# Weighting each attention step in two halves of 256 query columns, with later ring jobs

**Profile.** The page is one execution under the profiler, slowest core; times in us unless marked ns, Lnnn a source line. Parts: engine busy times, 40 slices in busy tenths (PEclk is TensorE's granted clock), DMA queues, the critical chain, the costliest instruction groups (busy, mean ns, idle before and its releaser), DMA issues. The chain is left out here.

```text
span 1046.4 us, 15198 instructions; the slowest of 8 cores (1029.6 to 1046.4 us)
## 1 busy us (share of the span) xinstructions
PE 812.8 (78%) x4275; PEld 386.7 (37%) x4275; DVE 466.3 (45%) x819; ACT 448.6 (43%) x892; POOL 175.5 (17%) x241
## 2 busy tenths in 40 slices
PE   5547888789998764968787778757359899887998
PEld 3313322222222432445544434545112222114898
DVE  2145667676630343624253254222588776104411
ACT  2402334567788312326425425411005677872121
POOL 3311012212121013400050051011100010112200
PEclk8756567899999985767788898888657999999999
DMA  7669302811000065000000000005790015402400
GB/s 138 134 129 129 57 29 62 112 37 41 28 14 12 3 188 167 0 4 2 3 0 3 4 1 3 3 3 80 131 117 11 4 12 166 174 12 62 121 1 11
DMA packets 65981, 57.77 MB, mean 55 GB/s; under 512 B 26513, under 2 KB 56846, under 8 KB 65902
## 3 DMA queue, kind: packets, MB, share of 16 engines
q1 hardware_dynamic: 65902, 56.80, 26.0%
HBM read 45.19 MB, written 8.41 MB: 51 GB/s over the span
## 5 line engine op out<-in xcount | busy, mean ns | idle before, releaser
L736 ACT ACTIVATE first_prob<-first_ps 128x512 f32<-128x512 f32 (+4 forms) x272 | 143.1, 562 | 98.1 <-PE first_ps L831 53.4
L751 DVE TENSOR_REDUCE first_mx<-first_ps 128x2 f32<-128x802 f32 (+5 forms) x160 | 147.5, 953 | 84.6 <-PE first_ps L805 51.4
L751 DVE TENSOR_REDUCE last_mx<-last_ps 128x2 f32<-128x802 f32 (+1 forms) x128 | 119.3, 984 | 40.7 <-PE last_ps L805 40.7
L736 ACT ACTIVATE last_prob<-last_ps 128x512 f32<-128x512 f32 (+1 forms) x208 | 115.4, 598 | 50.2 <-PE last_ps L828 49.7
L828 PE MATMUL last_ps<-last_late_qpack,last_late_kpack 112*128 112x512 bf16 (+1 forms) x208 | 74.2, 397 | 9.2 <-ACT last_prob L736 7.6
L828 PE MATMUL first_ps<-first_cross_qpack,first_cross_kpack 112*128 112x512 bf16 (+1 forms) x208 | 74.8, 395 | 6.1 <-ACT first_prob L736 5.7
L1632 PE MATMUL local_ps<-local_hnT,local_w 128*128 128x256 f32 (+1 forms) x192 | 56.2, 450 | 23.9 <-ACT local_gel L1388 23.1
L805 PE MATMUL last_ps<-last_late_kpack,last_late_qpack 48*128 48x401 bf16 (+1 forms) x256 | 52.5, 405 | 24.8 <-DVE last_mx L751 21.9
L805 PE MATMUL first_ps<-first_cross_kpack,first_cross_qpack 48*128 48x401 bf16 (+1 forms) x256 | 48.6, 385 | 19.1 <-DVE first_beside_rest L241 7.4
L1614 PE MATMUL local_ps<-local_wqkv,local_hT 128*128 128x512 f32 x96 | 54.3, 708 | 10.0 <-DVE local_by_cos L1462 5.0
L843 PE MATMUL first_ps<-first_prob,first_cross_vals 128*17 128x512 f32 (+1 forms) x416 | 55.6, 606 | 1.9 <-ACT first_sums L723 1.7
(11 more groups left out here) (294 smaller groups left out, 1218.3 us busy)
## 6 DMA issues: line engine op xcount, KB each, us to landing
tail_w<-in_L_ffn_W SPq DMA_DIRECT2D x8, 1024.0 KB, 8.0
first_cross_kpack<-cross_kspill SPq DMA_DIRECT2D x24, 200.1 KB, 10.5
last_late_kpack<-late_kspill SPq DMA_DIRECT2D x24, 200.1 KB, 10.7
moe_w<-in_L_ffn_W SPq DMA_DIRECT2D x8, 512.0 KB, 8.3
local_wqkv<-in_L_ffn_wqkv SPq DMA_DIRECT2D x2, 1536.0 KB, 8.8
local_w<-in_L_ffn_w SPq DMA_DIRECT2D x2, 1364.0 KB
late_kspill<-first_beside_parts SPq DMA_DIRECT2D x6, 300.8 KB, 4.5
first_rden<-first_den_spill SPq DMA_DIRECT2D x28, 64.0 KB, 2.0
```

Source lines behind the costliest of these rows:

```text
L736: nc.scalar.activation(prob[0:rows, i % PROBS, q0:T], ps[0:rows, SCORE_BANK + i % S2_RING, q0:T], ACT.Exp, scale=SCALE).then_inc(exp_done, 1)
L751: nc.vector.tensor_reduce(mx[:, n % MAXES, two:two + NT + 1:NT, ch], jobs.two_banks(job)[:, :, 0:it.score_columns(qt, ch)[1]], AX_X, ALU.m ...
```

**Old kernel.**

| what | value |
|---|---|
| median of the runs | 1041.09 us (1039.09 to 1108.99) |
| profiled execution: its time / span of the slowest core | 1047.94 us / 1046.4 us |
| spans of the eight cores | 1029.6 to 1046.4 us |
| TensorE matmul busy | 812.8 us (78%) |
| VectorE busy | 466.3 us (45%) |
| ScalarE busy | 448.6 us (43%) |
| GpSimd busy | 175.5 us (17%) |

**Computes.**

```python
x = x + L0_xattn(layernorm(x), ctx)   # causal self attention + cross attention, 16 heads of 16
x = x + L0_ffn(layernorm(x))          # two layers of local attention and a gated FFN
x = x + L1_xattn(layernorm(x), ctx)   # cross attention, 16 heads of 16
x = x + L1_ffn(layernorm(x))          # top-2 of 8 experts
# x: (4, 512, 256), ctx: (4, 1601, 128), f32
# each attention, for 512 queries and 512 (causal) or 1601 keys:
y = softmax(q @ k.T / 4) @ v          # per head; y is then projected and added to x
```

**Change tried.**

`weigh` is called twice for a step: for query columns 0 to 255 behind the second score and for 256 to 511 behind the third, in place of once for all 512 behind the second. In the causal attention a half without columns is left out. The semaphore for a finished weighting is raised behind the second half. There are 11 weight tiles instead of 10. The jobs of a step that stood behind the third score (the middle third of the list) now stand behind the fourth.

```diff
@@ -51,7 +51,8 @@
 EARLY_LOOKS = 12
 OWN_BANKS = [0, 1, 2, 3]
 LAG = 2
-PROBS = 10
+PROBS = 11
+WEIGH_HALF = T // 2
 SPLIT_RING, PREP_RING = 4, 8
 WARM_UP = 12
 KEY_CHUNK = 401
@@ -831,19 +832,21 @@
                     ins = nc.tensor.matmul(out[:, q0:q0 + P], k["identb"][:], k["q_from_k"][:], start=False, stop=True)
                 ins.then_inc(s2_mm, 1)
 
-            def weigh(s):
+            def weigh(s, half):
                 n, kt = steps[s]
                 it, g = groups[n]
                 rows = it.ktiles[kt][1]
-                q0 = first_query(n, kt)
+                q0 = max(first_query(n, kt), half * WEIGH_HALF)
+                q1 = (half + 1) * WEIGH_HALF
                 pe.wait_ge(exp_done, HG * (s + 1))
                 if kt == 0 and n:
                     pe.wait_ge(sums_out, n)
-                for j in range(HG):
-                    ins = nc.tensor.matmul(ps[32 * j:32 * j + D + 1, AV_BANK, q0:T], it.vals[0:rows, kt, g * HG + j, :],
-                                           prob[0:rows, (HG * s + j) % PROBS, q0:T], start=(kt == 0), stop=(kt == it.KT - 1),
-                                           skip_group_check=True)
-                ins.then_inc(av_mm, 1)
+                for j in range(HG if q0 < q1 else 0):
+                    ins = nc.tensor.matmul(ps[32 * j:32 * j + D + 1, AV_BANK, q0:q1], it.vals[0:rows, kt, g * HG + j, :],
+                                           prob[0:rows, (HG * s + j) % PROBS, q0:q1], start=(kt == 0 and half == 0),
+                                           stop=(kt == it.KT - 1), skip_group_check=True)
+                if half:
+                    ins.then_inc(av_mm, 1)
 
             def make(job):
                 if job[0] == "look":
@@ -877,16 +880,17 @@
             for s in range(STEPS):
 
                 between = [job for job, _ in through_ring(s)]
-                after = [(0, 2, 3)[i * 3 // len(between)] for i in range(len(between))]
+                after = [(0, 3, 3)[i * 3 // len(between)] for i in range(len(between))]
                 for m in range(HG):
                     score(s, m)
-                    if m == 1 and s >= LAG:
-                        weigh(s - LAG)
+                    if m in (1, 2) and s >= LAG:
+                        weigh(s - LAG, m - 1)
                     for job, when in zip(between, after):
                         if when == m:
                             make(job)
             for s in range(STEPS - LAG, STEPS):
-                weigh(s)
+                for half in range(2):
+                    weigh(s, half)
             pe.wait_ge(sums_out, NGR)
             nc.tensor.matmul(ps[:, SCORE_BANK, :], k["spread"][:], sums[:], start=True, stop=True).then_inc(spread_mm, 1)
             pe.wait_ge(setup["wo_in"], 16 * HG)
```

**Estimate beforehand.** In the attention stages, the look loop was to bind three-job steps, nearly full TensorE two-job steps, and ScalarE's exps no-job steps after the change. Terms +18 +3 +4 -6 = +19 us gave 1060 us, range 1044 to 1073.

**Effect.** Change in run time: +2.2%.

The changed kernel takes 1065.12 us against 1041.47 us: a ratio of 1.022, 95% interval 1.018 to 1.026. It is slower by 2.2%; the interval has 2% in it, so slower is clear and slower by over 2% is not. The profiled execution took 1066.38 us, its slowest core 1064.9 us (cores 1042.6 to 1064.9).

The account below looks back on a forecast made before the run.

Parts of the forecast that it names:

- steps with three jobs: Attention stages, about 40 steps: a loop through the looks binds, 3.50 us becoming about 3.95 us, +18 us in all.
- The 0.45 us: Growth forecast for each three-job step's loop: one more score, 0.33 us, and a second first weight load, 0.13 us.
- one more score in the loop: Three-job steps: the second look moves behind the fourth score, so one more score of 0.33 us lies in the loop.
- the second half's first weight load: Weighing of 0.98 us includes 0.13 us first load; if each half pays it, two halves take 1.11 us.
- Steps with two jobs: Attention stages, about 25 steps: TensorE nearly full at 2.85 us; the second load costs 0.13 us, +3 us in all.
- Steps without jobs: About 40 steps: undivided weighing starves ScalarE; in halves its four exps, 2.4 us, bind; 0.15 us less each, about -6 us.
- The self-attention: Its 16 steps: looks come in longer runs against two buffers, estimated +4 us; a 10 us loss would give 1066 us.
- The sum: Whole kernel: +18 +3 +4 -6 = +19 us, giving 1060 us; slower by over 2% had chance 0.45.

**Why the prediction was right, and where its parts were off.**

The forecast was 1060 us in a range of 1044 to 1073, no change within 2% but on the slow side, with 0.45 for slower by over 2%. Measured was 1065.1 us, slower by 2.2% (1.8 to 2.6%), just on the other side of the 2% that the forecast thought a little likelier not to be passed.

In what follows a score is one of the four 128 x 512 products of a step whose exp ScalarE takes, a weighing is the multiplication of a step's four exps by the values, and a look is a pair of matmuls whose result VectorE reduces to maxima. Looks are the jobs of a step and share a ring of two buffers.

**The main cause: the second look was moved behind the fourth score, in a loop that already set the pace.** With the jobs of a step put back to their old places and the halves left in, the kernel took 1041.3 us, that is all of the 24 us back. With the jobs moved and the weighing left whole it took 1054.1 us, about half of the loss; the other half needs the moved jobs and the halves together. In steps with three jobs TensorE's first look must wait until VectorE has reduced the second look of the step before. The period is the way of TensorE's program from the first to the second look, plus look, reduction and release, 1.59 us. The forecast said 3.50 us before and about 3.95 us after. The trace showed 3.50 and 3.95 us, the way between the looks growing from 1.91 to 2.36 us. Shortening the reductions by 0.41 us shortened this period by 0.41 us. That settles that the loop binds these steps, and not TensorE's total work.

**The 0.45 us was right in sum but not in its parts.** The forecast took 0.33 us for one more score in the loop and 0.13 us for the second half's first weight load. With the jobs moved and the weighing whole, the period was 3.72 us: the added score costs 0.22 us, since it directly follows another one. With the halves alone it was 3.63 us: 0.13 us. The last 0.10 us exists only in the combination, in which the second half stands between the third and the fourth score.

**The second half's weight load: right where a score stands between the halves, its size read from the wrong thing.** The forecast took 0.13 us from a row as the time of the weighing's first load. That row is the stretch of all eight recorded loads; one load took 0.09 to 0.10 us. That the halves cost just 0.13 us is therefore luck in the size. With both halves directly behind one another the weighing took 0.99 us, no more than the whole one, although it has twice as many products and loads, and the periods were those of before (3.51, 2.72 and 2.58 us). So not every half pays, only one that follows another kind of operation. The loads show the difference. In a row of three scores of the kernel before, the three loads take 0.33 us and the products start over 0.44 us, since the load of the second and of the third is recorded 0.22 us ahead of its product:

```profile
919.24 0.33 PEld L828 LDWEIGHTS last_ps<-last_late_qpack,last_late_kpack 112*128 112x128 bf16 x3 [0.85 <-issue]
919.24 0.82 PE L828 MATMUL last_ps<-last_late_qpack,last_late_kpack 112*128 112x512 bf16 x3
```

Behind a change of kind, from score to half and from half to score among them, it is recorded within 0.01 us of its own product's start. The Trainium skill, TensorE: Matmul & The Clock Gate, section Step-by-step: what each phase is for, says that the engine pulls a weight load ahead of a running product if their row groups do not conflict or if it goes to the background weight buffer. The trace agrees that loads are pulled ahead in a run of like operations (score after score 0.22 us), and shows that they are not where a score is followed by a look or a weighing, which takes 0.32 us; which of the two conditions fails there no run shows. A load of 0.09 to 0.10 us that is no longer hidden has the size of the 0.10 us, but no run separates it from any other price of the change.

**Steps with two jobs: the term was too small.** The forecast was that TensorE is nearly full, with 2.85 us of work, and loses the 0.13 us. The step took 2.72 us before and lost 0.23 us (2.95 us). The missed part, in both numbers, is an adjacency: before, a step's fourth score was followed by the first score of the next step, and the two took 0.54 us. With the look behind the fourth score each costs 0.32 us to the next operation. With the jobs at their old places and halves, the same steps took 2.85 us, so 0.10 us hangs on the place of the look. In the 21 steps of this kind that is 5 us where 3 were forecast.

**Steps without jobs: right in what starves ScalarE, wrong in what binds afterwards.** The forecast was that the undivided weighing starves ScalarE (shown: with the halves directly behind one another these steps stayed at 2.58 us), and that in halves ScalarE's four exps, 2.4 us at 0.6 us each, bind. The steps came down from 2.57 to 2.19 and 2.31 us. Exps that follow one another start 0.48 to 0.49 us apart, and four took 2.07 us in the kernel before:

```profile
913.97 2.07 ACT L736 ACTIVATE last_prob<-last_ps 128x512 f32<-128x512 f32 x4 [0.52 <-PE last_ps L828]
```

So ScalarE's work does not fill even 2.19 us, and after the change it still idled about 0.28 us in two steps before its row of exps. What fills the step now is TensorE's own program: two halves of 0.56 us, two scores of 0.32 us ahead of a half, and two of 0.22 us ahead of another score are 2.20 us. The last 19 periods of each stage gained 4.7 us in the late and 2.5 us in the first cross attention, 7.2 us against a forecast of 6. This nearness is luck too: a step gained up to 0.39 us where 0.15 was forecast, and fewer of them than the forecast's 40 were wholly without jobs.

**The self-attention**, an estimate of +4 us for looks that come in longer runs against two buffers, measured +4.4 us. No run shows how it came about. With the halves alone this attention took 1.2 us less than before, with the jobs moved alone 1.2 us more, and with both and the shortened reductions 0.5 us less; but the lower clock held for anything from 22.6 to 39.0 us of it in these traces, so these differences cannot be told from the clock's.

**The sum.** Steps with three jobs or more whose period grew by about 0.45 us (0.37 to 0.62) were 29 and not 40, so this term was 13 us and not 18. With +5, -7 and +4.4 us for the others the forecast's terms come to about 15 us, of a forecast of 19. The rest of the 22.8 us in the attentions was in no term: some 3 us at the beginning of the late attention, some 3 us in the third to sixth period of the first cross attention (25.3 instead of 22.6 us), and about 2 us in stretches at the lower clock on single cores.

**What was not forecast: the beginning of the late attention.** Its first two periods took 5.8 and 5.0 us instead of 4.4 and 3.5 us, some 3 us. The windows of the slowest core of each kernel show why (window, span, busy times, then the granted clock, DMA share and GB/s). Before:

```profile
795.00:800.00 5.00, 4.67 (x26) 0.90 (x26) 3.17 (x4) 2.98 (x5) 0.00 (x0) 0.86 0.00 0
800.00:805.00 5.00, 4.67 (x29) 1.31 (x25) 3.58 (x5) 3.24 (x6) 0.00 (x0) 1.00 0.00 0
```

After:

```profile
800.00:805.00 5.00, 4.77 (x25) 0.89 (x25) 1.98 (x4) 2.25 (x4) 0.00 (x0) 0.50 0.01 2
805.00:810.00 5.00, 4.63 (x28) 0.96 (x26) 2.69 (x3) 1.89 (x4) 0.00 (x0) 0.57 0.00 0
810.00:815.00 5.00, 3.82 (x31) 0.98 (x27) 3.59 (x4) 3.26 (x6) 0.00 (x0) 1.00 0.01 3
```

After the change the clock was at its lower level of 1.2 GHz until about 809 us, with the first weighing at 801.2 us; before, the weighing began at 794.9 us and the clock was at 2.4 GHz from about 796 us. So more steps ran at half clock. It was so on every core: the clock rose 8 to 15 us after the first weighing on all eight, and before the change 1 to 3 us after it on seven. The program order of the loop is not enough to explain it: the kernel with the same order and shortened reductions had the rise after 2 to 3.4 us on seven cores, and its first two periods took 4.7 and 3.5 us. With the halves alone or the moved jobs alone three cores of eight had the late rise. Whether this belongs to the change is open: it was not tried apart.

**What to carry to other kernels.**

Where two engines hand a small ring of buffers to each other, write down the loop of one buffer: the way in program order from one use to the next, plus production, consumption and release. Whatever is placed on this way costs its length in every round even if both engines show idle time (0.22 us for the score here, with the weighing whole). That work placed outside of the way costs nothing until the engine itself is full follows from the same picture, but no run here tried it. Division of a long operation so that another engine does not starve pays only in the steps in which that engine's starving sets the pace: here it won about 0.3 us in a step without looks and lost 0.13 us in one with them, and at the old places of the jobs the balance was zero (1041.3 us).

**What the runs showed of the hardware.**

A score (112 rows, 512 columns, bf16) that follows a score starts 0.22 us after it at the full clock; followed by a look or a weighing it holds TensorE for 0.32 us. A change of the kind of operation behind a score thus costs 0.10 us, about the 0.09 to 0.10 us of one recorded weight load, and in these steps the order of operations decides whether it is paid. A weight load is recorded 0.22 us ahead of its product in a row of scores and at its own product behind a change of kind. Eight f32 products of 256 columns in four column groups take the same 0.99 us as four of 512 when they stand together, and 2 x 0.56 us with a score between them. ScalarE's exp of 128 x 512 takes 0.60 us alone, and exps in a row start 0.48 to 0.49 us apart.
